# One weight load moved from SyncE's queue to ScalarE's, and one warm-up matmul fewer

## The chip, the cores and the metric

The kernel runs on all 8 NeuronCores of one Trainium2 chip. Each core computes 512 of the 4096 rows of the batch with its own copy of the weights; the cores don't talk to each other. The metric is the device time in microseconds (us) of the slowest core. Each core has TensorE (PE, matmuls; PEld is its weight load), VectorE (DVE), ScalarE (ACT), GpSimd (POOL) and SyncE (SP), each with an instruction stream of its own, and 16 DMA engines that move data from HBM to SBUF. SPq, ACTq and so on are the instruction sequencers of these engines; DMA issues stand there.

## The reference, cut to what matters

```python
oh = jax.nn.one_hot(z, C, dtype=jnp.float32).reshape(B, N * C)   # z: 4096 x 48 integers below C = 48
x = oh @ w1.T + b1                                               # w1: 512 x 2304
x = jax.nn.relu(_bn(x, g1, be1, m1, v1))
x = x @ w2.T + b2                                                # w2: 256 x 512
x = jax.nn.relu(_bn(x, g2, be2, m2, v2))
for i in range(NRD):                                             # two residual blocks, 256 wide
    r = x
    h = jax.nn.relu(_bn(x @ rw1[i].T + rb1[i], rg1[i], rbe1[i], rm1[i], rv1[i]))
    h = _bn(h @ rw2[i].T + rb2[i], rg2[i], rbe2[i], rm2[i], rv2[i])
    x = jax.nn.relu(h + r)
return (x @ wout.T + bout).reshape(-1)
```

## The kernel before

The first layer (fc1) is the large one: 2304 input features are cut into 18 chunks of 128 (16 positions of z by 8 categories), and each chunk multiplies a one-hot tile of 128 x 512 batch columns with 128 x 512 weights into four PSUM accumulators. The weights are float32 and are split in two so that TensorE can take them in a faster float format: ACT copies a chunk as `w1_hi` (rounded), DVE subtracts it from the raw weights as `w1_lo`, and TensorE multiplies both. So a chunk is 8 matmuls of 512 columns: 4 with the hi part, 4 with the lo part. Chunks 0 to 2 (`HALVED` = 3) are split in two halves of 256 weight columns, so that TensorE can begin with the first half: for each half 2 hi matmuls and 2 lo matmuls (lines 231 to 241).

The raw weights come in 9 loads, all issued by SP in this order behind a small load of the first 16 rows of z (lines 192 to 200): loads 0 to 3 bring one chunk each (256 KB), load 4 brings chunks 4 and 5 (512 KB), loads 5 to 8 three chunks each (768 KB). Behind loads 4 and 6 stands a load of further rows of z (`z_wide`), and at the end the vectors, the output weights and the weights of the dense layers (1536 KB). SP waits for nothing between them. Each load has its own semaphore; ACT waits for it ahead of its copies of the chunk (lines 358 and 363), and takes the chunks in order.

ACT's program begins with one activation on a single element (`table_probe`, line 354), ahead of which the function table is loaded. Then it waits for load 0.

TensorE's program is in order too. It begins with five matmuls of 512 columns on constants (line 296), then two that spread z over the partitions (lines 299 and 302; DVE makes the one-hot tiles from their result), then `fill(5)`: five matmuls of 256 columns on constants (line 228, called from line 304). They write a PSUM tile that the first real matmul overwrites, so they compute nothing; they keep TensorE at work while chunk 0 is under way. Then come chunks 0 to 17 of fc1, and behind them the dense layers, the residual blocks and the output (lines 311 to 345), with the normalizations on ACT and DVE. The output leaves in two stores, one issued by SP (line 204) and one by ACT (line 407).

Of the kernel before, what the change touches and what calls it, by code (L numbers as in the profile page):

```python
# [12 lines left out]
P = 128  # L13
# [21 lines left out]
W1_LOADS = [1, 1, 1, 1, 2, 3, 3, 3, 3]  # L35
W1_FIRST = [sum(W1_LOADS[:i]) for i in range(len(W1_LOADS))]
LOAD_OF_CHUNK = [i for i, n in enumerate(W1_LOADS) for _ in range(n)]


Z_WIDE_BEHIND = [4, 6]  # L40


HALVED = 3
# [28 lines left out]
def bn_res(i, second):  # L72
    return M1 + M2 + (2 * i + second) * M2
# [6 lines left out]
def mlp_kernel(nc, z_t, w1_t, dense_t, bn_vectors, wout_t, bout, y):  # L80
    with ExitStack() as ctx:
        def sb(name, shape, dt=F32):
            return ctx.enter_context(nc.sbuf_tensor(name, shape, dt))
# [4 lines left out]
        def sem(name):  # L88
            return ctx.enter_context(nc.semaphore(name))


        w1_raw = sb("w1_raw", [P, CHUNKS, HD1])
# [40 lines left out]
        w1_in = [sem(f"w1_in{i}") for i in range(len(W1_LOADS))]  # L133
# [42 lines left out]

        block = ctx.enter_context(nc.Block())

        @block.sync
        def _(sp):  # L180
            def load_w1(i):
                chunks = slice(W1_FIRST[i], W1_FIRST[i] + W1_LOADS[i])
                rows = slice(W1_FIRST[i] * P, (W1_FIRST[i] + W1_LOADS[i]) * P)
                sp.dma_start(w1_raw[:, chunks, :],  # L184
                             w1_t[rows, :].rearrange("(p c) h -> p c h", c=W1_LOADS[i])
                             ).then_inc(w1_in[i], 16)

            def load_z_wide(g):
                sp.dma_start(z_wide[:, g - 1, :], z_t[g * NG:(g + 1) * NG, :].partition_broadcast(CG)
                             ).then_inc(z_wide_in[g - 1], 16)  # L190

            sp.dma_start(z_rows[:, :], z_t[:NG, :]).then_inc(z_in, 16)  # L192
            for i in range(len(W1_LOADS)):
                load_w1(i)
                if i in Z_WIDE_BEHIND:
                    load_z_wide(1 + Z_WIDE_BEHIND.index(i))
            sp.dma_start(vectors[:, :, :], bn_vectors).then_inc(vectors_in, 16)
            sp.dma_start(wout[:, :], wout_t).then_inc(wout_in, 16)
            sp.dma_start(bout_sb[:, :], bout).then_inc(bout_in, 16)
            sp.dma_start(dense_w[:, :, :], dense_t).then_inc(dense_in, 16)  # L200

            sp.wait_ge(y_early_ready, 3)
            early = slice(0, half + quarter)
            sp.dma_start(y[:, early], y_row[:, early]).then_inc(y_stored, 16)

            sp.wait_ge(y_stored, 16 * 2)
# [13 lines left out]
        def _(pe):  # L220
# [5 lines left out]
            def fill(count):  # L226
                for _ in range(count):
                    nc.tensor.matmul(fc1_ps[M1 - 1][:, :FILL], one_w, one_rows[:, :FILL],
                                     start=True, stop=True)
# [65 lines left out]
            for _ in range(WARM_UP):  # L295
# [5 lines left out]
            pe.wait_ge(z_exact_ready, 2)  # L301
            nc.tensor.matmul(z_ps[:, :], pick[:, :, :].rearrange("n c g -> n (c g)"),
                             z_exact[:, :], start=True, stop=True).then_inc(z_spread, 1)
            fill(5)
            for k in range(HALVED):
                fc1_halved_chunk(k)
            for k in range(HALVED, TAIL_START):
# [6 lines left out]
            for i in range(BLOCKS):  # L314
                for n, (cols, _, odd) in enumerate(parts):
                    layer(odd, cols, w_res(i, 0), x[i], M2, x_ready[i], M2 * n, first_summed[i])
                if i < BLOCKS - 1:
                    for n, (cols, even, _) in enumerate(parts):
                        layer(even, cols, w_res(i, 1), hid[i], M2, hid_ready[i], M2 * n,
                              second_summed[i])  # L320
# [26 lines left out]
        @block.scalar  # L347
        def _(act):
            def norm_relu(out, sums, col):
                return nc.scalar.activation(out, sums, ACT.Relu, bias=bn_shift[:, col:col + 1],  # L350
                                            scale=bn_scale[:, col:col + 1])


            nc.scalar.activation(table_probe[:, :], nc.const_aps.tensor(0.0, [1, 1], F32), ACT.Sqrt)


            for k in range(HALVED):
                act.wait_ge(w1_in[LOAD_OF_CHUNK[k]], 16)
                for cols in HALVES:
                    nc.scalar.activation(w1_hi[:, k, cols], w1_raw[:, k, cols],  # L360
                                         ACT.Copy).then_inc(w1_hi_ready, 1)
            for k in range(HALVED, CHUNKS):
                act.wait_ge(w1_in[LOAD_OF_CHUNK[k]], 16)
                nc.scalar.activation(w1_hi[:, k, :], w1_raw[:, k, :],  # L364
                                     ACT.Copy).then_inc(w1_hi_ready, 1)

            act.wait_ge(bn_step, 1)
            nc.scalar.activation(bn_tmp[:, 1, :], bn_tmp[:, 0, :], ACT.Sqrt).then_inc(sqrt_ready, 1)
            act.wait_ge(bn_ready, 1)
            for m in range(M1):  # L370

                act.wait_ge(fc1_summed, m + 1)
                norm_relu(h1[:, m, :], fc1_ps[m][:, :], BN_FC1 + m).then_inc(h1_ready, 1)
            for n, (cols, even, _) in enumerate(parts):
                for m in range(M2):

                    act.wait_ge(fc2_summed, M2 * n + m + 1)
                    norm_relu(x[0][:, m, cols], even[m][:, cols],
                              BN_FC2 + m).then_inc(x_ready[0], 1)
            for i in range(BLOCKS):  # L380
                for n, (cols, _, odd) in enumerate(parts):
                    for m in range(M2):

                        act.wait_ge(first_summed[i], M2 * n + m + 1)
                        norm_relu(hid[i][:, m, cols], odd[m][:, cols],
                                  bn_res(i, 0) + m).then_inc(hid_ready[i], 1)
                for n, cols in enumerate([part[0] for part in
                                          (parts if i < BLOCKS - 1 else tail_parts)]):
                    for m in range(M2):
                        if i == BLOCKS - 1 and n == len(tail_parts) - 1 and m == M2 - 1:  # L390
                            continue

                        act.wait_ge(presum_ready[i], M2 * n + m + 1)
                        col = bn_res(i, 1) + m
                        nc.scalar.activation(x[i + 1][:, m, cols], presum[i][:, m, cols], ACT.Relu,  # L395
                                             bias=bn_shift[:, col:col + 1]
                                             ).then_inc(x_ready[i + 1], 1)

            act.wait_ge(bout_in, 16)
            for q in (1, 2):  # L400

                act.wait_ge(y_summed, q)
                nc.scalar.activation(y_row[:, quarters[q]], y_out[q], ACT.Identity,
                                     bias=bout_sb[:, 0:1]).then_inc(y_early_ready, 1)

            act.wait_ge(y_late_ready, 1)
            act.dma_start(y[:, quarters[3]], y_row[:, quarters[3]]).then_inc(y_stored, 16)
# [153 lines left out]
```

## Time and profile before

| | us |
|---|---|
| median of 3 runs (64.93 to 65.05) | 64.97 |
| time of the profiled execution | 64.61 |
| span of its slowest core (core 2), first to last instruction | 62.8 |
| spans of the 8 cores | 61.7 to 62.8 |
| TensorE (matmul) busy on core 2 | 59.9, 95% of the span |
| VectorE busy | 28.3 |
| ScalarE busy | 26.1 |
| DMA queue q1 (all of SP's transfers), share of 16 engines' span | 36.0% |

The time is counted for the slowest core; between its first and its last instruction lie 62.8 us, and the 1.8 us to 64.61 lie around them. A matmul's end is modelled by the profiler, and the next begins before the last one's end, so the pace of TensorE is read from the distance of starts and not from durations. A group "x2" or "x4" is that many instructions in a row, with the start of the first.

### The profile page before, as it was taken

The page shows a single profiled execution, that of the slowest core. Times are in us where ns is not written, and L with a number is a line of the kernel's source. Part 1 is how long each engine was busy: PE and PEld are TensorE (multiplying, and loading weights), DVE is VectorE, ACT ScalarE, POOL GpSimd, SP SyncE. Part 2 cuts the span into 40 slices and gives each one's busy share as a digit, 9 for nine tenths or more (in the row PEclk, how much of TensorE's full clock was granted, in tenths as well). Part 3 has the DMA queues.
Part 4 walks back from the last instruction along what each step waited for, and adds up shares of the span by engine and source line. Part 5 has one row for each costly group of instructions (what it writes and reads, how often), then busy time and mean ns, then how long its engine had stood idle before and what let it go on. Part 6 is the DMA issues. An engine that isn't in the chain of part 4 may idle for free.

```text
span 62.8 us, 769 instructions; the slowest of 8 cores (61.7 to 62.8 us)
## 1 busy us (share of the span) xinstructions
PE 59.9 (95%) x276; PEld 48.0 (76%) x276; DVE 28.3 (45%) x68; ACT 26.1 (42%) x51; POOL 1.0 (2%) x7
## 2 busy tenths in 40 slices
PE   5999989999999999999999999999999999999970
PEld 1348857878888888888888888888888888889940
DVE  3459719579999899977000000000000055003880
ACT  5435044257580686010000456223056644852970
POOL 6000000000000000000000000000000000000000
PEclk9999999999999999999999999999999999999999
DMA  0399899999999995200000000000000000000000
GB/s 0 138 232 137 256 344 240 284 387 331 258 254 373 412 369 250 123 0 10 0 0 0 0 0 0 0 0 0 0 0 10 0 0 0 0 0 0 0 0 1
DMA packets 2041, 6.93 MB, mean 110 GB/s; under 512 B 484, under 2 KB 486, under 8 KB 1910
## 3 DMA queue, kind: packets, MB, share of 16 engines
q1 hardware_dynamic: 2036, 6.89, 36.0%
q8 instruction: 2, 0.03, 0.2%
q14 instruction: 1, 0.01, 0.0%
q10 hardware_dynamic: 2, 0.00, 0.0%
HBM read 6.89 MB, written 0.00 MB: 110 GB/s over the span
## 4 chain that ended last, share of the span: by engine, by line
PE 82%; DMA 10%; SPq 2%; ACT 1%; issue 1%; DVE 1%
PE fc_ps L223 47%; PE fc_ps L271 14%; PE even_ps L271 11%; DMA w_raw<-w_t 10%; PE odd_ps L271 5%; PE odd_ps L283 1%; PE fc_ps L283 1%; PE fc_ps L290 1%; SPq L184 1%; ACT w_hi L360 1%; SPq L192 1%; DVE y_row L512 1%; PE even_ps L290 1%
## 5 line engine op out<-in xcount | busy, mean ns | idle before, releaser
L223 PE MATMUL fc_ps<-onehot,w_hi 128*128 128x512 f32 x72 | 22.1, 402 | 0.2 <-ACT w_hi L360 0.2
L223 PE MATMUL fc_ps<-onehot,w_lo 128*128 128x512 f32 x72 | 21.4, 392 | 0.0
L223 PEld LDWEIGHTS fc_ps<-onehot,w_hi 128*128 128x128 f32 x72 | 13.5, 191 | 3.9 <-issue 0.8
L223 PEld LDWEIGHTS fc_ps<-onehot,w_lo 128*128 128x128 f32 x72 | 13.6, 190 | 3.2 <-DVE w_lo L435 0.2
L435 DVE TENSOR_TENSOR w_lo<-w_raw,w_hi 128x512 fp32r<-128x512 f32 (+1 forms) x21 | 12.6, 611 | 3.5 <-ACT w_hi L360 2.2
L498 DVE SCALAR_TENSOR_TENSOR presum<-even_ps,bn_scale,x 128x256 f32<-128x256 f32 x4 | 1.8, 484 | 25.2 <-PE even_ps L271 25.2
L364 ACT ACTIVATE w_hi<-w_raw 128x512 fp32r<-128x512 f32 x15 | 8.5, 623 | 6.6 <-DMA w_raw<-w_t 6.6
L350 ACT ACTIVATE h<-fc_ps,bn_shift,bn_scale 128x512 f32<-128x512 f32 x4 | 3.1, 780 | 8.9 <-PE fc_ps L223 8.9
L427 DVE TENSOR_SCALAR onehot<-z_wide,cats 128x512 fp32r<-128x512 int32 x12 | 5.8, 482 | 0.0
L395 ACT ACTIVATE x<-presum,bn_shift 128x256 f32<-128x256 f32 (+1 forms) x9 | 3.9, 471 | 3.3 <-DVE presum L498 3.2
L360 ACT ACTIVATE w_hi<-w_raw 128x256 fp32r<-128x256 f32 x6 | 2.1, 408 | 5.1 <-DMA w_raw<-w_t 5.1
L271 PE MATMUL odd_ps<-x,dense_w 128*128 128x256 f32 x16 | 3.8, 379 | 0.0
L271 PE MATMUL fc_ps<-x,dense_w 128*128 128x256 f32 x16 | 3.8, 379 | 0.0
L271 PE MATMUL even_ps<-hid,dense_w 128*128 128x256 f32 x16 | 3.8, 379 | 0.0
L427 DVE TENSOR_SCALAR onehot<-even_ps,cats 128x512 fp32r<-128x512 f32 x5 | 3.7, 745 | 0.0
L271 PE MATMUL fc_ps<-h,dense_w 128*128 128x256 f32 x16 | 3.6, 379 | 0.0
L271 PE MATMUL even_ps<-h,dense_w 128*128 128x256 f32 x16 | 3.6, 379 | 0.0
L271 PEld LDWEIGHTS even_ps<-h,dense_w 128*128 128x128 f32 x16 | 3.0, 190 | 0.4
L271 PEld LDWEIGHTS odd_ps<-x,dense_w 128*128 128x128 f32 x16 | 3.0, 190 | 0.4
L271 PEld LDWEIGHTS fc_ps<-h,dense_w 128*128 128x128 f32 x16 | 3.0, 190 | 0.4
L271 PEld LDWEIGHTS fc_ps<-x,dense_w 128*128 128x128 f32 x16 | 3.0, 190 | 0.4
L271 PEld LDWEIGHTS even_ps<-hid,dense_w 128*128 128x128 f32 x16 | 3.0, 190 | 0.4
(54 smaller groups left out, 33.7 us busy)
## 6 DMA issues: line engine op xcount, KB each, us to landing
w_raw<-w_t SPq DMA_DIRECT2D x4, 768.0 KB, 13.4
dense_w<-dense_t SPq DMA_DIRECT2D x1, 1536.0 KB, 18.6
w_raw<-w_t SPq DMA_DIRECT2D x4, 256.0 KB, 4.9
w_raw<-w_t SPq DMA_DIRECT2D x1, 512.0 KB, 9.2
z_wide<-z_t SPq DMA_DIRECT2D x2, 256.0 KB
vectors<-bn_vectors SPq DMA_DIRECT2D x1, 35.0 KB, 15.7
z_rows<-z_t SPq DMA_DIRECT2D x1, 32.0 KB, 1.7
wout<-wout_t SPq DMA_DIRECT2D x1, 1.0 KB, 15.3
```

The lines of the kernel that those rows point to most:

```text
L184: sp.dma_start(w1_raw[:, chunks, :], w1_t[rows, :].rearrange("(p c) h -> p c h", c=W1_LOADS[i])).then_inc(w1_in[i], 16)
L223: return nc.tensor.matmul(fc1_ps[m][:, :], w[:, k, cols], onehot[:, k % SLOTS, :], start=first, stop=last)
L271: last = nc.tensor.matmul(out_ps[m][:, cols], dense_w[:, w_chunk + k, m * P:(m + 1) * P], src[:, k, cols], start=(k == 0), stop=(k == k_ch ...
L283: last = nc.tensor.matmul(out_ps[m][:, cols], dense_w[:, w_chunk + k, m * P:(m + 1) * P], src[:, k, cols], start=(k == 0), stop=(k == k_ch ...
L290: return nc.tensor.matmul(y_out[q], wout[:, m:m + 1], x[BLOCKS][:, m, quarters[q]], start=(m == 0), stop=(m == M2 - 1))
L350: return nc.scalar.activation(out, sums, ACT.Relu, bias=bn_shift[:, col:col + 1], scale=bn_scale[:, col:col + 1])
L360: nc.scalar.activation(w1_hi[:, k, cols], w1_raw[:, k, cols], ACT.Copy).then_inc(w1_hi_ready, 1)
L364: nc.scalar.activation(w1_hi[:, k, :], w1_raw[:, k, :], ACT.Copy).then_inc(w1_hi_ready, 1)
L395: nc.scalar.activation(x[i + 1][:, m, cols], presum[i][:, m, cols], ACT.Relu, bias=bn_shift[:, col:col + 1]).then_inc(x_ready[i + 1], 1)
L427: nc.vector.tensor_scalar(onehot[:, k % SLOTS, :], indices, cats[:, cg:cg + 1], None, ALU.is_equal).then_inc(onehot_ready, 1)
L435: nc.vector.tensor_tensor(w1_lo[:, k, cols], w1_raw[:, k, cols], w1_hi[:, k, cols].bitcast(F32), ALU.subtract).then_inc(w1_lo_ready, 1)
L498: nc.vector.scalar_tensor_tensor(presum[i][:, m, cols], sums[m][:, cols], bn_scale[:, col:col + 1], x[i][:, m, cols], ALU.mult, ALU.add).t ...
```

## The change

Load 2 (chunk 2 of the weights, 256 KB) is no longer issued by SP between loads 1 and 3, but by ACT, in program order behind the activation on one element and ahead of ACT's wait for load 0. SP issues all the others in the old order. The helper that issues a load now takes the engine as an argument. And TensorE runs four fillers in place of five.

```diff
 Z_WIDE_BEHIND = [4, 6]
+BY_ACT = 2
...
+        def load_w1(engine, i):
+            chunks = slice(W1_FIRST[i], W1_FIRST[i] + W1_LOADS[i])
+            rows = slice(W1_FIRST[i] * P, (W1_FIRST[i] + W1_LOADS[i]) * P)
+            engine.dma_start(w1_raw[:, chunks, :],
+                             w1_t[rows, :].rearrange("(p c) h -> p c h", c=W1_LOADS[i])
+                             ).then_inc(w1_in[i], 16)
+
         @block.sync
         def _(sp):
-            def load_w1(i):
...
             sp.dma_start(z_rows[:, :], z_t[:NG, :]).then_inc(z_in, 16)
             for i in range(len(W1_LOADS)):
-                load_w1(i)
+                if i != BY_ACT:
+                    load_w1(sp, i)
                 if i in Z_WIDE_BEHIND:
                     load_z_wide(1 + Z_WIDE_BEHIND.index(i))
...
-            fill(5)
+            fill(4)
...
             nc.scalar.activation(table_probe[:, :], nc.const_aps.tensor(0.0, [1, 1], F32), ACT.Sqrt)
+            load_w1(act, BY_ACT)
```

## Rows read from the trace of the kernel before

**Rows 1.** Spans of the cores: core, span, mean granted clock of TensorE.

```profile
core 0: 62.6 us, clock 1.000
core 1: 61.7 us, clock 1.000
core 2: 62.8 us, clock 1.000
```

**Rows 2.** Chain of waits, core 2: start, length, what.

```profile
2.10 6.59 DMA w_raw<-w_t
8.69 0.02 issue
8.71 0.43 ACT w_hi L360
9.14 0.14 issue
9.28 29.62 PE fc_ps L223 x128
```

**Rows 3.** Timeline, core 2, PE: start, length, line, operation.

```profile
4.72 1.17 PE L223 MATMUL fc_ps<-onehot,w_hi 128*128 128x512 f32 x2
...
6.20 0.63 PE L223 MATMUL fc_ps<-onehot,w_hi 128*128 128x512 f32 x2
...
8.49 0.62 PE L223 MATMUL fc_ps<-onehot,w_lo 128*128 128x512 f32 x2
9.28 0.70 PE L223 MATMUL fc_ps<-onehot,w_hi 128*128 128x512 f32 x2 [0.16 <-ACT w_hi L360]
9.82 0.62 PE L223 MATMUL fc_ps<-onehot,w_lo 128*128 128x512 f32 x2
...
11.20 1.08 PE L223 MATMUL fc_ps<-onehot,w_hi 128*128 128x512 f32 x4
12.12 1.08 PE L223 MATMUL fc_ps<-onehot,w_lo 128*128 128x512 f32 x4
13.04 1.14 PE L223 MATMUL fc_ps<-onehot,w_hi 128*128 128x512 f32 x4
```

**Rows 4.** Timeline, core 0, PE.

```profile
3.62 1.27 PE L228 MATMUL fc_ps<-const-bfloat16-1.0 128*128 128x256 bf16 x5
4.54 1.20 PE L223 MATMUL fc_ps<-onehot,w_hi 128*128 128x512 f32 x2
5.54 1.05 PE L223 MATMUL fc_ps<-onehot,w_lo 128*128 128x512 f32 x2
6.39 0.69 PE L223 MATMUL fc_ps<-onehot,w_hi 128*128 128x512 f32 x2
...
11.04 1.08 PE L223 MATMUL fc_ps<-onehot,w_hi 128*128 128x512 f32 x4
```

**Rows 5.** Timeline, core 1, PE, the start of chunk 3.

```profile
10.14 1.08 PE L223 MATMUL fc_ps<-onehot,w_hi 128*128 128x512 f32 x4
```

**Rows 6.** Timeline, core 2, ACT.

```profile
0.73 1.28 ACT L354 ACT_TABLE_LOAD   x1 [0.73 <-PEq L554]
2.03 0.20 ACT L354 ACTIVATE table_probe<-const-float32-0.0 1x1 f32<-1x1 f32 x1
4.16 1.37 ACT L360 ACTIVATE w_hi<-w_raw 128x256 fp32r<-128x256 f32 x4 [1.93 <-DMA w_raw<-w_t]
...
12.23 1.15 ACT L364 ACTIVATE w_hi<-w_raw 128x512 fp32r<-128x512 f32 x2 [1.95 <-DMA w_raw<-w_t]
```

**Rows 7.** Timeline, core 4, ACT, its copies of chunk 2.

```profile
6.78 0.73 ACT L360 ACTIVATE w_hi<-w_raw 128x256 fp32r<-128x256 f32 x2 [1.06 <-DMA w_raw<-w_t]
```

**Rows 8.** Timeline, core 2, SP's queue: the loads 0 to 4.

```profile
1.18 2.30 SPq L184 DMA_DIRECT2D w_raw<-w_t  x5
```

**Rows 9.** Half-microsecond windows, core 2: busy by engine, PEclk, DMA share, GB/s.

```profile
1.50:2.00 0.50, 0.50 (x2) 0.15 (x1) 0.25 (x2) 0.50 (x1) 0.16 (x1) 1.00 0.23 62
2.00:2.50 0.50, 0.50 (x3) 0.15 (x1) 0.01 (x1) 0.22 (x2) 0.00 (x0) 1.00 0.17 61
2.50:3.00 0.50, 0.50 (x3) 0.10 (x1) 0.47 (x2) 0.00 (x0) 0.00 (x0) 1.00 0.49 193
3.00:3.50 0.50, 0.50 (x3) 0.21 (x2) 0.10 (x1) 0.00 (x0) 0.00 (x0) 1.00 0.99 381
```

**Rows 10.** The same of core 0.

```profile
4.50:5.00 0.50, 0.50 (x3) 0.50 (x2) 0.50 (x2) 0.35 (x2) 0.00 (x0) 1.00 0.00 0
```

**Rows 11.** POOL's last operation and, of line 81, the drain behind it: duration ns, start us.

```profile
1.11 0.55 POOL L217 MEMSET z_exact<- 128x512 bf16 x1
L81 POOLq DRAIN  x1: 877/877/877, 0.8 to 0.8; - x1
```

More of the change, by code:

```diff
@@ L177, in mlp_kernel @@
         block = ctx.enter_context(nc.Block())
+        def load_w1(engine, i):
[4 more added lines that the diff above has]
+                             ).then_inc(w1_in[i], 16)
         @block.sync
         def _(sp):
-            def load_w1(i):
[L182 to L186, printed above, removed]
             def load_z_wide(g):
```

## The prediction

> **What bounds the kernel now.** I began with the cores, since the time is that of the slowest one: 62.8 us on core 2, 62.6 on core 0, 61.7 on core 1 [rows 1]. Next the chain of waits of core 2: from 9.28 us on it is TensorE alone, 128 matmuls of fc1 in 29.62 us (0.231 each) and then the rest, and just ahead of them stand ScalarE's copy of chunk 2 and 6.59 us of waiting for its load [rows 2]. So nothing behind chunk 2 costs this core anything, and what is to be won lies ahead of 9.28.
>
> The same is seen by comparing cores. Chunk 3 begins at 11.20 on core 2, at 11.04 on core 0, at 10.14 on core 1 [rows 3 to 5]. Span less this start is 51.6 in all three [rows 1, 3 to 5]. From chunk 3 on all cores run alike; the slowest core is the one that starts chunk 3 last. Two things make it late.
>
> First, the load of chunk 2. On core 2 the last lo matmuls of chunk 1 start at 8.49; at the pace of 0.46 us for a pair chunk 2 could start at 8.95, and it starts at 9.28; its next pair comes at 9.82 where 9.74 would follow [rows 3]. Together 0.33 + 0.08 = 0.41 us. Core 0 has no such gap. The load's arrival varies: ScalarE takes it up at 8.71 on core 2, at 6.78 on core 4 [rows 2, 7].
>
> Second, TensorE's slow start. The windows give a granted clock of 1.00 throughout [rows 9], but the starts say otherwise: on core 0 the pair at 5.54 takes until 6.39, 0.43 us for 512 columns, which is the 1.2 GHz level; at 11.20 to 12.12 on core 2 four take 0.92, 0.23 each, near the 2.4 GHz level [rows 3, 4]. Core 0 ran at the low level into the pair that starts at 6.39. Chunk 0 starts there after its fifth filler, about 4.69 (pair at 5.54 less two times 0.43). At 0.229 a matmul the 24 of chunks 0 to 2 would take 5.50 and chunk 3 start at 10.19; it starts at 11.04, so the slow start costs core 0 0.85 us. Core 2 pays 11.20 - 4.72 - 5.50 = 0.98, of which 0.41 is chunk 2's gap and 0.57 the slow start. The rise comes at another moment on each core, and the latest one sets the time as much as chunk 2 does.
>
> **The change part by part.**
>
> *Load 2 leaves SP's queue.* SP issues loads 0 to 4 in 2.30 us from 1.18 on, so some 0.43 for each of the 256 KB ones [rows 8]; load 3 and all behind it are issued 0.43 earlier. That moves no end by itself: data is queued on the engines anyway. Loads 0 and 1 keep their place.
>
> *ScalarE issues it.* The issue itself occupies ScalarE's sequencer for about one SP issue, 0.43; ScalarE is idle from 2.23 to 4.16 [rows 6], so that is hidden. When does it happen? After the probe it would be 2.23, about where SP issued it (2.10). But a sequencer can be ahead of its engine: GpSimd's closing drain begins at 0.8 while its last memset begins only at 1.11 [rows 11]. If ScalarE does likewise, the issue comes near 0.8, ahead of load 0. No row shows which; bounds 0.8 and 2.23. Either way chunk 2 now has a queue of its own and need not stand behind loads 0 and 1. There is room: the engines move 62, 61 and 193 GB/s in the windows from 1.5 to 3.0, against 381 in the next [rows 9], so 413 KB of those 1.5 us go unused, and from 4.5 to 5.0 core 0 moves nothing at all with loads 2 to 4 already issued [rows 10, 8]. Chunk 2 has 262 KB. I take it that it lands before 7 us on every core (core 4's time of now), so the 0.41 of core 2 goes.
>
> *What is late next.* With 0.41 won, core 2 wants chunk 4 at 13.04 - 0.41 = 12.63, and ScalarE takes up its load at 12.23 and needs 0.58 for the first copy (1.15 for two) [rows 3, 6]. That is ready at 12.81, and TensorE starts some 0.1 behind: 12.9. So if load 4 stays where it is, only some 0.1 of the 0.41 is kept. If chunk 2 uses the idle time, load 4 has 262 KB fewer ahead of it, at 270 GB/s about 1 us, and the whole 0.41 is kept. I take this, for the same reason as above; the other end is 0.1.
>
> *What it may cost.* Sharing the engines can delay load 0. Its copies begin at 4.16 and TensorE follows at 4.72 [rows 6, 3]; a delay passes on. For the issue at 2.23 I put it at 0, since load 0's data was then mostly under way; for 0.8 at up to one issue and some shared moving, 0.4 us. On a core that is still at the low level a delay costs only half (the work not done at 0.43 a matmul is done later at 0.23), so 0.2 on core 0. The value taken is 0; the end is kept for the range. Load 1 has slack: chunk 0 fills TensorE until about 7.
>
> *Four fillers.* On core 0 the fifth filler stands between TensorE and chunk 0: fillers start 0.21 apart ((1.27 - 0.42)/4, with 0.42 for the last), so without it chunk 0 starts at 4.54 in place of 4.69 [rows 4]. The 0.15 are won at the low level, so worth 0.07. On core 2 chunk 0 waits for its copy, and the filler is worth nothing; it leaves TensorE idle by 0.2 more ahead of it. If that puts the rise of the clock later by as much, it costs 0.1. Bounds -0.07 to +0.1; I take -0.07 on core 0 and 0 on core 2.
>
> *The sum.* Core 2: 62.8 - 0.41 = 62.4. Core 0: 62.6 - 0.07 = 62.53, now the slowest. The span falls by 0.27, the profiled execution's 64.61 to 64.34. The three timed runs lie 0.36 above that execution; I apply the same difference to their median: 64.97 - 0.27 = 64.70.
>
> The Trainium skill ("DMA: Bandwidth & Descriptors", section "Issuing engines are not separate DMA queues") says that transfers issued by different engines run on the same 16 DMA engines and interleave, and that a second issuer saves only the time of issuing. By that rule chunk 2 finds no extra room and the sum would be nothing but the fillers' 0.07 us. No run here yet shows two queues loading at once; the idle stretch of [rows 10] is what speaks for room.
>
> **The rivals.**
>
> *Nothing gained (64.90).* Chunk 2's bytes keep their turn, because what makes the engines stand still is not SP's queue but something common to all, or the timed runs have a core with a late rise of the clock and no gap at chunk 2, like core 0 now. Then only the filler counts: 64.97 - 0.07 = 64.90. For it: core 0 is only 0.2 behind core 2 without any gap at chunk 2 [rows 1, 4]. The skill's rule above leads here too. Against it: the gap of 0.41 is on the slowest core. The case where load 4 doesn't move belongs here (62.8 - 0.1, so 64.87).
>
> *Chunk 0 or 1 is pushed back (65.2 to 66).* One mechanism: ScalarE's sequencer issues at 0.8, ahead of load 0, and chunk 2's data goes first. Load 0 comes later by the time that 262 KB need at 381 GB/s, 0.69 us, and TensorE idles so much longer behind four fillers than it did behind five. A core at the low level loses half of it, 0.34, and a rise of the clock that is put off as long adds as much again by half of 0.69 (0.35): 62.6 + 0.69, less the filler's 0.07: 63.2, or 65.3 to 65.6 on the median's scale. If it is load 1 that is shifted behind the idle stretch and arrives where chunk 2 does now, at 6.8 to 8.7, TensorE waits for chunk 1 (wanted at about 7.1) up to 1.6 us and a little more for the copy; up to 66. It decides from a delay of load 0 of some 0.5 us; below that, core 0's loss is no more than core 2's gain. For it: the drain of [rows 11]; against: the unused room in the windows up to 3.0.
>
> **How the numbers follow.** The forecast has 0.38, nothing gained 0.30, pushed back 0.32. Its own range is 64.45 to 64.83 (the loss of the gap in full or by half, filler on either side). A measurement of this kernel can tell about 0.2% (0.13 us) from no change, so faster is below 64.84 and slower above 65.10. A part of the forecast's case falls within that, and a part of the nothing-gained case falls below it: faster 0.38, same 0.30, slower 0.32. The range that leaves out no more than 2 in 10 reaches from 64.35 to 65.5.
>
> **What would show it.** Right: ScalarE's copies of chunk 2 begin before 7.5 on every core, no wait stands ahead of chunk 2 in the chain of the slowest core, load 4 is taken up before 12, and span less the start of chunk 3 stays 51.6. The ScalarE queue's row tells when the issue came; at 0.8 with chunk 0's copies later than 4.5 the second rival is under way. A pair of matmuls at 0.85 us beyond 6.9 us on some core would show a later rise of the clock. The prediction is wrong if chunk 0 starts later on all cores, or if the slowest core is one where chunk 2 was never late.

## The result and the profile after

The changed kernel takes 67.02 us (median of 6 runs, 66.49 to 68.1) against 65.01 for the kernel before beside it: a ratio of 1.0304 with a 95% interval of 1.0254 to 1.0354. It is slower by 2.0 us, outside the range given. The profiled execution took 67.25 us, 2.64 more than that of before. The ratios, here and below, leave out runs in a second, slower state that both kernels show now and then; the medians and ranges keep them.

The cores of the kernel after: span and mean granted clock. Before they were 61.7 to 62.8 us [rows 1].

```profile
core 0: 63.0 us, clock 1.000
core 1: 65.4 us, clock 1.000
core 2: 63.5 us, clock 1.000
core 3: 64.3 us, clock 1.000
core 4: 64.2 us, clock 1.000
core 5: 63.6 us, clock 1.000
core 6: 62.8 us, clock 1.000
core 7: 62.6 us, clock 1.000
```

The slowest is now core 1, which was the quickest of the three shown before. Its chain of waits (start, length, what) is this:

```profile
1.17 4.94 DMA w_raw<-w_t
6.14 0.43 ACT w_hi L364
6.70 34.73 PE fc_ps L226 x144
```

In [rows 2] the last wait ahead of TensorE's long run was for chunk 2. Now it is for load 0: all 144 matmuls of fc1 stand behind it, and chunk 2 no longer stands in the chain at all. The timeline of the same core says how that came about (start, length, engine and line, operation, and in brackets the idle time before and what ended it):

```profile
0.73 1.28 ACT L357 ACT_TABLE_LOAD   x1 [0.73 <-PEq L558]
0.74 0.37 SPq L194 DMA_DIRECT2D z_rows<-z_t  x1
0.80 0.40 ACTq L183 DMA_DIRECT2D w_raw<-w_t  x1
1.17 1.82 SPq L183 DMA_DIRECT2D w_raw<-w_t  x4
3.51 0.48 DVE L483 CAST z_exact<-z_rows 16x256 bf16<-16x256 int32 x2 [1.76 <-DMA z_rows<-z_t]
6.14 0.72 ACT L364 ACTIVATE w_hi<-w_raw 128x256 fp32r<-128x256 f32 x2 [3.91 <-DMA w_raw<-w_t]
7.37 1.34 ACT L364 ACTIVATE w_hi<-w_raw 128x256 fp32r<-128x256 f32 x4 [0.51 <-DMA w_raw<-w_t]
```

The third row is where it begins: ScalarE's sequencer issues load 2 at 0.80, while its engine is still inside the table load that runs from 0.73 to 2.01. That is ahead of load 0 (1.17) and only 0.06 behind the small load of z. This was the lower of the two bounds that the prediction set for the issue; the forecast had worked with either. The Trainium skill ("Perfetto Trace Analysis", section "Sequencer Loop") says that a sequencer pushes an engine's instructions into a queue and reads on; the row at 0.80 agrees.

The z rows are taken up at 3.51 and chunk 0's copies begin at 6.14. On core 1 before, it was 2.52 and 3.97:

```profile
2.52 0.48 DVE L479 CAST z_exact<-z_rows 16x256 bf16<-16x256 int32 x2 [0.77 <-DMA z_rows<-z_t]
...
3.97 0.72 ACT L360 ACTIVATE w_hi<-w_raw 128x256 fp32r<-128x256 f32 x2 [1.74 <-DMA w_raw<-w_t]
```

Over all cores chunk 0's copies began at 3.73 to 4.48 and now begin at 4.41 to 6.14. Compared core by core they are 0.49 to 2.17 later; the middle of the eight is 0.67, and core 1 is the extreme. The last row shown of core 1 after says that chunk 2's data isn't late any more: chunk 1's two copies and chunk 2's two follow each other as one group of four. But ScalarE takes the chunks in order, so the early chunk 2 lies there and waits for 0 and 1.

TensorE on core 1 after, in the same columns:

```profile
3.94 0.37 PE L302 MATMUL odd_ps<-z_exact,pick 128*128 128x256 bf16 x1 [0.87 <-DVE z_exact L483]
...
4.53 1.06 PE L231 MATMUL fc_ps<-const-bfloat16-1.0 128*128 128x256 bf16 x4
6.70 1.19 PE L226 MATMUL fc_ps<-onehot,w_hi 128*128 128x512 f32 x2 [1.11 <-ACT w_hi L364]
...
8.54 1.05 PE L226 MATMUL fc_ps<-onehot,w_hi 128*128 128x512 f32 x2
9.39 0.89 PE L226 MATMUL fc_ps<-onehot,w_lo 128*128 128x512 f32 x2
10.12 0.63 PE L226 MATMUL fc_ps<-onehot,w_hi 128*128 128x512 f32 x2
...
13.79 1.08 PE L226 MATMUL fc_ps<-onehot,w_hi 128*128 128x512 f32 x4
```

It stands idle twice that it did not before: 0.87 us ahead of spreading z and 1.11 us ahead of chunk 0. And its pairs stay about 0.85 us apart (the 1.2 GHz level) into the pair that starts at 9.39; on core 0 before, the last such pair started at 6.39 [rows 4].

With the prediction's own measures, the slowest core before (core 2) against the slowest after (core 1):

| | core 2 before | core 1 after | difference |
|---|---|---|---|
| start of chunk 0 | 4.72 | 6.70 | +1.98 |
| gap at chunk 2 | 0.41 | 0 | -0.41 |
| slow clock: chunk 3's start, less chunk 0's, less 5.50, less the gap | 0.57 | 1.59 | +1.02 |
| start of chunk 3 | 11.20 | 13.79 | +2.59 |
| span less that start | 51.6 | 51.6 | 0 |

The span grew by 2.6, so the account closes: 0.41 was won as forecast, and 3.0 were lost ahead of chunk 2. It sets two different cores side by side, each the slowest of its run. Compared with themselves, cores show how unequal the price is. Cores 3 and 4 start chunk 0 later by 0.58 and 0.66 and chunk 3 later by 2.12 and 2.19. Core 0 starts chunk 0 later by 0.67 and chunk 3 by only 0.39.

On five cores (0, 1, 3, 4 and 5) the first pair of chunk 0 now takes the 1.0 us of the low level; before it was two (0 and 2).

### The profile page after: what moved, and what is told of

It reads as the page before. It is cut to its first block, busy times and chain, and to the rows that moved or that the text cites. A ratio compares the mean times of both kernels' runs of the same rounds, so it can differ in the third digit from the quotient of the medians.

```text
span 65.4 us, 767 instructions; the slowest of 8 cores (62.6 to 65.4 us)
## 1 busy us (share of the span) xinstructions
PE 60.6 (93%) x275; PEld 48.8 (75%) x275; DVE 28.2 (43%) x68; ACT 26.0 (40%) x51; POOL 1.0 (2%) x7
## 4 chain that ended last, share of the span: by engine, by line
PE 87%; DMA 8%; ACT 1%; SPq 1%; DVE 1%; issue 0%
PE fc_ps L226 53%; PE fc_ps L274 13%; PE even_ps L274 11%; DMA w_raw<-w_t 8%; PE odd_ps L274 5%; PE odd_ps L286 1%; PE fc_ps L286 1%; PE fc_ps L293 1%; ACT w_hi L364 1%; SPq L194 1%; DVE y_row L516 1%; PE even_ps L293 0%
## 5 line engine op out<-in xcount | busy, mean ns | idle before, releaser
L226 PE MATMUL fc_ps<-onehot,w_lo 128*128 128x512 f32 x72 | 22.1, 402 | 0.0
L226 PEld LDWEIGHTS fc_ps<-onehot,w_hi 128*128 128x128 f32 x72 | 14.0, 196 | 4.6 <-issue 1.6
L226 PEld LDWEIGHTS fc_ps<-onehot,w_lo 128*128 128x128 f32 x72 | 14.1, 196 | 3.2
```

What stands on the lines that cost most here:

```text
L226: return nc.tensor.matmul(fc1_ps[m][:, :], w[:, k, cols], onehot[:, k % SLOTS, :], start=first, stop=last)
```

## The experiments

Three theories went into the first four runs; the expectations of the later ones name theirs themselves. **A**: load 2 goes ahead of load 0, and what comes late is z and chunk 0. **B**: the fifth filler was needed. **C**: a second queue is itself bad for the first. Diffs are against the kernel before unless told otherwise. Each time is set beside the median of the kernel before, run beside it on the same chip: 65.07, 64.89 or 64.94.

**The filler alone.**

```diff
-            fill(5)
+            fill(4)
```

> The kernel before with four fillers in place of five, nothing else. Theory A (order: load 2 moves ahead of load 0 and beside the small load of z, both land later, TensorE starts chunk 0 later, idles, and its clock rises later): 64.8 to 65.3 us, since no load is touched. Theory B (the missing filler alone puts the clock's rise off): most of the 2 us, 66.5 to 67.2. Theory C (two queues loading at once is what costs, in whatever order): 64.8 to 65.3.

65.24 us against 65.07, ratio 1.0039 [0.9983, 1.0095]: no difference that can be told. B falls as the cause of 3%.

**The move alone** (the change, with five fillers).

```diff
             nc.scalar.activation(table_probe[:, :], nc.const_aps.tensor(0.0, [1, 1], F32), ACT.Sqrt)
+            load_w1(act, BY_ACT)
...
             fill(5)
```

> The changed kernel with five fillers again, so load 2 on ScalarE's queue alone. Theory A: 66.6 to 67.2, the whole loss less at most 0.2 for the filler. Theory B: back to 65.0 to 65.4. Theory C: 66.6 to 67.2.

67.06 us, 1.0234 [1.0114, 1.0354]. The interval is wide but clear of 1: the move alone loses 1.1 to 3.5%, and so the move is the loss.

**The order alone, with one queue.** SP issues everything; load 2 stands ahead of load 0 and behind z.

```diff
-            for i in range(len(W1_LOADS)):
+            for i in [2, 0, 1] + list(range(3, len(W1_LOADS))):
...
-            fill(5)
+            fill(4)
```

> No second queue: SyncE issues everything as before, but load 2 stands ahead of load 0 (z, 2, 0, 1, 3, ...); four fillers. Theory A: 65.8 to 67, load 0 lands 0.7 to 1 us later; a little less than the change costs, because z isn't beside load 2. Theory C: 64.8 to 65.3. If it costs clearly more than 67, the order alone is worse than the change.

67.26 us, 1.0331 [1.0237, 1.0425]: as slow as the change, without any second queue, and slower than the 65.8 to 67 of theory A. C isn't needed to explain the loss. TensorE on core 6, the slowest (timeline):

```profile
3.52 1.06 PE L228 MATMUL fc_ps<-const-bfloat16-1.0 128*128 128x256 bf16 x4
6.23 1.19 PE L223 MATMUL fc_ps<-onehot,w_hi 128*128 128x512 f32 x2 [1.65 <-ACT w_hi L360]
...
9.78 0.82 PE L223 MATMUL fc_ps<-onehot,w_hi 128*128 128x512 f32 x2
```

z is on time here (DVE takes it up at 2.50), so there is one idle stretch in place of two, a longer one, and again the low level lasts until about 10. So a loss of this size does not need a late z. Load 0 is somewhat later here than in the change (its copies begin at 4.86 to 6.24, against 4.41 to 6.14).

**Issue load 2 later** (against the changed kernel): ScalarE waits until z has landed.

```diff
+            act.wait_ge(z_in, 16)
             load_w1(act, BY_ACT)
```

> The changed kernel, but ScalarE waits for the small load of z before it issues load 2, so the issue comes at about 2.1 to 2.4 us, behind the issues of loads 0 and 1; still on its own queue, four fillers. Theory A: 64.6 to 65.3, chunk 0 starts on TensorE at 4.4 to 5.0 as before. Theory C: 66 to 67, chunk 0 or 1 late because two queues share the engines. Theory B: 66.5 to 67.2.

70.19 us (68.84 to 70.92) against 65.07; there is no ratio for it. All three theories missed. Chunk 0 was on time (starts of 4.35 to 4.86 on all cores), so A's diagnosis of the front holds, but A's forecast of a gain does not. ACT and TensorE on core 2 (timeline), and TensorE's clock in windows (busy of PE, PEld, DVE, ACT, POOL with counts, granted clock, DMA share, GB/s):

```profile
2.67 0.39 ACTq L183 DMA_DIRECT2D w_raw<-w_t  x1
...
12.18 0.72 ACT L365 ACTIVATE w_hi<-w_raw 128x256 fp32r<-128x256 f32 x2 [5.75 <-DMA w_raw<-w_t]
12.74 1.19 PE L226 MATMUL fc_ps<-onehot,w_hi 128*128 128x512 f32 x2 [3.96 <-ACT w_hi L365]
```

```profile
11.00:11.50 0.50, 0.00 (x0) 0.00 (x0) 0.00 (x0) 0.00 (x0) 0.00 (x0) 1.00 1.19 279
...
12.00:12.50 0.50, 0.00 (x0) 0.00 (x0) 0.00 (x0) 0.32 (x1) 0.00 (x0) 0.50 0.90 320
```

Load 2, issued at 2.67, is taken up 9.5 us later. TensorE waits 3.96 us for it, and in that wait its granted clock falls from 1.00 to 0.50. The DMA queues of core 2 between 4 and 6 us (packets, MB, share of 16 engines; q1 is SP's, q10 the one of ScalarE's load):

```profile
q1 hardware_dynamic: 165, 0.31, 92.7%
q10 hardware_dynamic: 6, 0.01, 1.7%
```

Behind SP's backlog, a load on the second queue got next to nothing (0 to 15 packets on the eight cores). The Trainium skill ("DMA: Bandwidth & Descriptors", section "Queues, rings and completion order") says that each DMA engine takes turns between the queues that it has work for, a packet at a time; 6 packets beside 165, with load 2 issued 1.3 us before this stretch, are not even turns, so here the measurement decides.

**The same, with SP held back** (against the changed kernel): SP also waits for load 0 to land before it issues load 3.

```diff
+                if i == BY_ACT + 1:
+                    sp.wait_ge(w1_in[0], 16)
                 if i != BY_ACT:
                     load_w1(sp, i)
...
+            act.wait_ge(z_in, 16)
             load_w1(act, BY_ACT)
```

> The kernel in which ScalarE waits for z before issuing load 2 (70.2 us), and SyncE in addition waits for load 0 to land before it issues load 3 and all behind it, so that load 2 has no large backlog of SyncE's beside it. If a queue with a large backlog beside it is what held load 2 back until 9.6 to 12.2, load 2 now lands before 7.5 and the time is 65 to 66.5. If load 2 lands at 9 or later again, something else than the backlog holds a second queue back, and the time stays above 67.5.

64.82 us against 64.89, 0.9996 [0.9957, 1.0035], below the 65 to 66.5 that was expected. On core 2, in the same stretch of 4 to 6 us, the queues read:

```profile
q10 hardware_dynamic: 144, 0.26, 75.8%
q1 hardware_dynamic: 50, 0.07, 45.0%
```

So SP's backlog is what had kept the second queue down. On core 2 everything the prediction wanted is there: chunk 0 on time, chunk 2 early, no gap. Chunk 3 starts at 10.19, a full 1.01 ahead of [rows 3]. Yet the span is 62.7. TensorE, core 2:

```profile
10.19 1.08 PE L228 MATMUL fc_ps<-onehot,w_hi 128*128 128x512 f32 x4
...
12.33 1.17 PE L228 MATMUL fc_ps<-onehot,w_hi 128*128 128x512 f32 x4 [0.15 <-ACT w_hi L371]
...
14.25 1.08 PE L228 MATMUL fc_ps<-onehot,w_hi 128*128 128x512 f32 x4
...
16.52 1.17 PE L228 MATMUL fc_ps<-onehot,w_hi 128*128 128x512 f32 x4 [0.27 <-ACT w_hi L371]
```

A chunk takes 1.83 us (eight matmuls at 0.229), so chunk 4 was due at 12.02, and chunk 6 one chunk behind the start of chunk 5, at 14.25 + 1.83 = 16.08. They start 0.31 and 0.44 late: on this core the waits for loads 4 and 5 took most of the gain. Load 4 is taken up at 11.56 here, 0.67 earlier than before [rows 6], and chunk 3 is 1.01 earlier, so load 4 did not keep up; how much of that is due to SP's wait is not shown.

Core 2 does not speak for all. On cores 5 and 7 of the same execution (spans of 62.6 and 62.5) TensorE shows no wait for a load up to chunk 3. They lose 0.89 and 0.82 to the low level ahead of chunk 3, as core 0 did before, and so start it at 11.07 and 10.93. So a late rise of the clock alone also keeps the time where it was. With one filler more it is the same: 65.16 us against 64.94, 1.004 [1.0003, 1.0076], within the 64.8 to 65.2 expected for a slowest core whose clock rises late.

> Load 2 on ScalarE's queue behind z, SyncE holding load 3 until load 0 has landed (64.82 us with four fillers), now with five fillers. A candidate that could beat both kernels: load 2 no longer comes late on any core, so the gap of 0.41 at chunk 2 goes. 64.5 to 64.9 if the slowest core was often one with such a gap; 64.8 to 65.2 if the slowest core is mostly one whose clock rises late.

**Late data, with TensorE kept busy** (against the changed kernel): seven warm-up matmuls in place of five and nine fillers in place of four, so that both idle stretches are filled.

```diff
-WARM_UP = 5
+WARM_UP = 7
...
-            fill(4)
+            fill(9)
```

> The changed kernel with TensorE kept at work while it waits: seven matmuls on constants ahead of the spreading of z in place of five, nine fillers in place of four; loads as in the changed kernel. If the late rise of TensorE's clock after idling is a part of the loss (theory A), it rises earlier and the time falls by 0.4 to 1.2 us against the changed kernel's 67.0, to 65.8 to 66.6, though chunk 0's data comes no earlier. If the loss is the lateness of the data alone, the time stays at 66.8 to 67.4 or grows by the fillers that are in the way.

65.43 us against 64.89, 1.0105 [1.003, 1.0181]. Of the change's 2.0 us only some 0.5 (by the medians) to 0.7 (by the ratio) is left, though chunk 0 still starts late (5.2 to 6.1); the expectation had 0.4 to 1.2 come back, and 1.3 to 1.5 did. The slowest core (TensorE, core 1):

```profile
4.36 2.01 PE L231 MATMUL fc_ps<-const-bfloat16-1.0 128*128 128x256 bf16 x9
6.12 0.71 PE L226 MATMUL fc_ps<-onehot,w_hi 128*128 128x512 f32 x2
6.66 0.62 PE L226 MATMUL fc_ps<-onehot,w_lo 128*128 128x512 f32 x2
...
11.70 1.07 PE L226 MATMUL fc_ps<-onehot,w_hi 128*128 128x512 f32 x4
```

Chunk 0 starts 0.58 earlier than on core 1 of the change, but chunk 3 2.09 earlier: its first pairs are 0.46 to 0.54 apart, the upper level at once. On core 1 the data was not as late as in the change (copies of chunk 0 at 4.62, not 6.14), so cores on which it came alike make the fairer comparison. On cores 3 and 4 of the change the copies begin at 5.06 and 4.96 and chunk 3 at 12.77 and 12.65. On cores 5 and 4 here the copies begin at 5.02 and 4.97 and chunk 3 at 11.60 and 11.14. With the data equally late, TensorE kept busy starts chunk 3 1.2 and 1.5 us earlier.

**Idling alone, with the data on time**: the kernel before without fillers.

```diff
-            fill(5)
```

> The kernel before without any filler: the data of all chunks comes when it did, but TensorE idles from about 3.7 to 4.6 us. If idling ahead of chunk 0 puts the rise of TensorE's clock off (the theory so far), the rise comes up to 1 us or more later on the slowest core and the time is 65.4 to 66.4. If idling costs nothing and only late data does, 64.7 to 65.1, as chunk 0 starts no later.

65.99 us against 64.94, 1.0156 [1.0099, 1.0214]: 1.0 us. The edit leaves out the fillers and nothing else, so TensorE stands idle ahead of chunk 0 (0.61 to 0.96 us on the eight cores) and the loads are as before. TensorE on core 7, the slowest (64.3 us):

```profile
4.52 1.19 PE L223 MATMUL fc_ps<-onehot,w_hi 128*128 128x512 f32 x2 [0.76 <-ACT w_hi L359]
...
9.78 0.84 PE L223 MATMUL fc_ps<-onehot,w_hi 128*128 128x512 f32 x2
10.45 0.63 PE L223 MATMUL fc_ps<-onehot,w_lo 128*128 128x512 f32 x2
...
12.75 0.62 PE L223 MATMUL fc_ps<-onehot,w_hi 128*128 128x512 f32 x2
```

The chunk starts on time and runs at the low level until about 10; 12.75 - 4.52 - 5.50 = 2.73 us lost. Core 4, the quickest (62.3 us), with 0.61 us of idle time, starts chunk 0 at 4.48 and chunk 3 at 10.18: 0.20 lost. The idle stretches are alike and the price is not. The time is that of the worst of the eight cores.

**More filler in the kernel before** (`fill(6)`): 64.79 us against 64.94, 0.9999 [0.9966, 1.0033].

> The kernel before with six fillers in place of five. The sixth delays chunk 0 by at most 0.2 us where its data is early, and closes an idle gap of 0.3 where it is late: 64.8 to 65.2 us, no change that can be told. If more work ahead of chunk 0 brings the clock's rise forward, 64.5 to 64.8.

So five fillers are enough in the kernel before.

**A late z alone.** The kernel before, but ScalarE issues the small z load (at 0.80), and SP begins with load 0 (at 0.74).

```diff
-            sp.dma_start(z_rows[:, :], z_t[:NG, :]).then_inc(z_in, 16)
...
+            act.dma_start(z_rows[:, :], z_t[:NG, :]).then_inc(z_in, 16)
```

> The kernel before, five fillers, but the small load of z (32 KB) is the one that ScalarE issues (at about 0.8 us), and SyncE begins with load 0 at 0.74 in place of 1.18. Theory A (what is issued first comes first, and chunk 0's start sets the time): chunk 0 starts 0.2 to 0.4 us earlier on all cores and the time is 64.5 to 64.9, if z isn't held back by load 0; if z lands at 2.5 to 3.5 as in the changed kernel, TensorE idles ahead of the spreading of z and the time is 65.0 to 66.

66.86 us against 64.89, 1.0339 [1.0263, 1.0415]. Both expectations gave less (at most 66). The 32 KB beside 256 KB took 2.6 to 3.5 us to land, against 1.7 to 2.1 alone in front. On core 7 TensorE waits ahead of spreading it, and chunk 0 follows at 5.81, chunk 3 at 13.38:

```profile
4.29 0.37 PE L298 MATMUL odd_ps<-z_exact,pick 128*128 128x256 bf16 x1 [1.23 <-DVE z_exact L479]
```

**All weights later**: SP waits for z before load 0, which is then issued at about 2.5 in place of 1.18, with five fillers and with twelve.

```diff
             sp.dma_start(z_rows[:, :], z_t[:NG, :]).then_inc(z_in, 16)
+            sp.wait_ge(z_in, 16)
```

> The kernel before, five fillers, all on SyncE in the old order, but SyncE waits for the small load of z before it issues load 0, so all weight loads are issued some 1.2 us later. Theory A: chunk 0 starts 1 to 1.4 us later on TensorE and the time is 66.2 to 67.2, about what the change costs, without any second queue or change of order. If the lateness of chunk 0 is absorbed (it is not the bound), 65.0 to 65.6. The stretch without DMA traffic comes about 1.2 us later, if it belongs to the loads, and at 4.5 to 5.5 again, if it belongs to the moment.

> The kernel in which all weight loads wait for z (66.92 us), with twelve fillers in place of five, so that TensorE doesn't idle while load 0 is late. If the idle time and its clock are most of the loss, 65.2 to 66.0. If the late data is most of it, 66.6 to 67.2.

With five: 66.92 us against 64.89, 1.0352 [1.0278, 1.0426]. With twelve: 65.94 against 64.94, 1.0138 [1.0063, 1.0214]. Loads 1.3 us late cost 2.0; about 1.0 of it goes when TensorE has work meanwhile. The first kernel also settles a side question. Core 0, windows:

```profile
6.00:6.50 0.50, 0.50 (x3) 0.33 (x4) 0.50 (x2) 0.43 (x3) 0.00 (x0) 1.00 0.00 0
```

The stretch without any DMA traffic, at 4.50 to 5.00 in [rows 10], has moved with the loads. In the changed kernel, with two queues, it is there too (0 GB/s from 4.00 to 4.50 on core 6).

## Why the prediction was wrong, step by step

*What bounds the kernel: right.* The slowest core is the one that starts chunk 3 last, and span less that start is 51.6 after as before. That all cores run alike from chunk 3 on was a little too wide: before, cores 5 and 7 need 51.9 and 52.0.

*ScalarE's issue: bounded rightly, and then priced as though it didn't matter which end held.* It came at 0.80. The prediction saw this coming from the drain of [rows 11] and still let the forecast stand on a delay of load 0 of nothing.

***The step that failed is the delay of load 0: "The value taken is 0", with 0.4 as the far end.*** Chunk 0's copies came 0.67 us later in the middle of the eight cores and up to 2.2 later (core 1, 3.97 to 6.14). The prediction's own sign of being wrong was there too: chunk 0 starts later on all eight cores. The argument for zero was the room of 413 KB before 3.0 [rows 9]. Only a third of it was filled: core 2 moved 0.30 MB from 1.5 to 3.0 in place of 0.16. In that stretch ScalarE's queue moved 0.15 to 0.25 MB per core, and SP's queue 0.03 to 0.05, hardly more than z (0.03), where it had moved 0.09 to 0.24 before. So load 2, issued first, took its bytes mostly out of what loads 0 and 1 would have had. The queues of core 1 between 1.5 and 4.5 us, and its window from 4.0 on:

```profile
q1 hardware_dynamic: 182, 0.31, 66.6%
q10 hardware_dynamic: 144, 0.26, 26.0%
```

```profile
4.00:4.50 0.50, 0.50 (x2) 0.21 (x3) 0.09 (x1) 0.00 (x0) 0.00 (x0) 1.00 0.13 16
```

Load 2 was moved whole (0.26 MB), z and parts of loads 0 and 1 got 0.31 MB, and then traffic all but stopped (16 GB/s). Load 0 landed only behind that, at 6.11 (1.17 + 4.94 in the chain). In the same stretch before, SP's queue alone had moved 0.61 MB on this core:

```profile
q1 hardware_dynamic: 344, 0.61, 90.4%
```

The Trainium skill's rule that the prediction weighed ("DMA: Bandwidth & Descriptors", section "Issuing engines are not separate DMA queues") is that transfers of two issuers interleave on the same engines. The trace agrees, nearly: from 1.5 to 4.5 two queues moved 0.57 MB on core 1 and 0.57 to 0.67 over all cores, one queue 0.61 and 0.52 to 0.61.

*A delay "costs only half" at the low level: the second term that failed, on the cores that set the time.* The half holds when the clock's rise stays where it is. So it was on core 0, for which the prediction used it: 0.67 of delay, 0.39 lost. On the slowest cores the rise moved, on core 1 into the pair that starts at 9.39. The account above has 1.98 us of delay and 1.02 us more of slow clock, so a delay cost one and a half times itself; on cores 3 and 4 it cost over three times itself. That idling alone costs time is shown by the kernel without fillers (1.0 us, data on time), and the kernel with TensorE kept busy returns 1.3 to 1.5 of the change's 2.0 us. The sum had this term under the filler alone, as at most 0.1; the second rival had it as 0.35.

*z: not thought of.* It was issued at the same time as before, but beside 256 KB, and landed 2.0 to 2.8 us after its issue in place of 1.7 to 2.1. By itself a longer delay of z cost as much as the whole change: it is taken up at 3.39 to 4.28 in that run, at 2.74 to 3.52 in the change. What is not separated is how much of the change's own 2.0 us is z's and how much load 0's. A late load 0 alone and a late z alone each cost as much, but each was later in its own run than in the change, and since TensorE needs both, they don't simply add.

*Chunk 2 early, its gap gone: right, and worth 0.41 in the account.* That it would be kept is not shown: in the kernel with SP held back the time is that of before, with the gain taken by later loads on one core and others held by a late rise of the clock.

*The filler: right as nothing*, at both four and six.

*The rivals.* "Nothing gained" fell. "Chunk 0 or 1 is pushed back", with a chance of 0.32, named the mechanism, its mark in the trace (issue at 0.8, copies of chunk 0 later than 4.5, which seven of the eight cores show) and the right sign. Its own price of 65.3 to 65.6 for chunk 0 was too small. Its delay of load 0, 0.69 us, is near the 0.67 of the middle core; what it lacked is the worst core (2.17, where the last of load 0 came behind the pause) and the clock, which it put at 0.35 and which took some 1.5 us on cores 1, 3 and 4 (chunk 3's delay less chunk 0's, each core compared with itself before).

## What to carry to other kernels

A DMA issue written behind an engine's work need not wait for it: here it went out at 0.80 us, and with a wait on a semaphore ahead of it at 2.67 (core 2). So ask which load this puts in front of the one that the first matmul needs. Ahead of the first matmul the order of the loads decided here, not the number of queues (67.26 us with one, 67.02 with two). And price idle time of TensorE ahead of its first real work for the slowest of all cores, where it can cost more than its length: 0.6 to 1.0 us of it cost from 0.2 to 2.7 us of slow clock. Fill it with work before looking for anything else.

## What the runs showed that was not expected

- A second queue can be starved: 6 packets to 165, and 9.5 us to landing, behind a backlog; with the backlog held back the same load took 3.6. It is the reverse in the changed kernel, where ScalarE's load was issued first and SP's queue got little before 3.0. Why the turns are so uneven was not found out.
- The pause of the DMA engines belongs to the loads, not to the moment or to a queue: with the loads issued 1.3 us later it comes some 1.5 us later. What causes it stays open.
- A small load was not quick beside a large one: 32 KB took 2.6 to 3.5 us in place of 1.7 to 2.1.
- The granted clock is shown as 1.00 in the first microseconds even where the distances of starts are those of the 1.2 GHz level; it did show 0.50 when the clock fell later, in the wait of 3.96 us.
- The moment of the rise differs between cores with the same program: 10.18 and 12.75 for chunk 3's start on two cores that began chunk 0 at 4.48 and 4.52.
